# Two graph attention blocks: softmax left unnormalised in the first block, weights centred, and all operations laid out in a new order with four graphs in flight

**Profiler page.** The page is one execution under the profiler, slowest core; times in us unless marked ns, Lnnn a source line. Parts: engine busy times, 40 slices in busy tenths (PEclk is TensorE's granted clock), DMA queues, the critical chain, the costliest instruction groups (busy, mean ns, idle before and its releaser), DMA issues.

```text
span 3653.5 us, 99726 instructions
## 1 busy us (share of the span) xinstructions
PE 3304.3 (90%) x32000; PEld 2332.6 (64%) x32000; DVE 3188.9 (87%) x12483; ACT 2036.5 (56%) x7179; POOL 1468.5 (40%) x1679
## 2 busy tenths in 40 slices
PE   5999999999999999999999999999999999999997
PEld 3666666666666666666666666666666666666665
DVE  7888888888888888888888888888888888888886
ACT  2555555555555555555555555555555555555555
POOL 1443444344344434443444344334434443443343
PEclk9999999999999999999999999999999999999998
DMA  2000000000000000000000000000000000000000
GB/s 100 20 15 15 17 18 15 15 18 18 15 15 20 15 15 15 20 15 15 17 18 15 15 20 15 15 15 20 15 15 17 18 15 15 20 15 15 15 20 10
DMA packets 61775, 67.40 MB, mean 18 GB/s; under 512 B 7216, under 2 KB 61744, under 8 KB 61744
## 3 DMA queue, kind: packets, MB, share of 16 engines
q1 hardware_dynamic: 61024, 67.00, 5.7%
q10 hardware_dynamic: 720, 0.01, 0.0%
HBM read 41.83 MB, written 25.17 MB: 18 GB/s over the span
## 4 chain that ended last, share of the span: by engine, by line
PE 44%; issue 17%; DVE 14%; POOL 14%; ACT 10%; ACTq 0%; DVEq 0%; POOLq 0%; DMA 0%; SPq 0%
PE bank L1036 8%; POOL pT_lo L368 8%; PE bank L1037 8%; PE bank L1038 8%; PE bank L1097 7%; PE bank L1044 5%; POOL rstd L355 5%; PE bank L1072 5%; DVE h_nat L629 4%; DVE row L741 4%; ACT pT L505 4%; DVE h_nat L750 2%; ACT pT_hi L503 2%; ACT prob L468 2%; PE bank L1124 1%
## 5 line engine op out<-in xcount | busy, mean ns | idle before, releaser
L1036 PE MATMUL bank<-wd_hi,hT_hi 128*128 128x384 f16 x2304 | 767.7, 333 | 13.5 <-DVE wd_lo L605 11.8
L1037 PE MATMUL bank<-wd_lo,hT_hi 128*128 128x384 f16 x2304 | 766.9, 333 | 0.0
L1038 PE MATMUL bank<-wd_hi,hT_lo 128*128 128x384 f16 x2304 | 764.5, 332 | 0.0
L361 POOL TENSOR_TENSOR self_val<-self_raw,bd 128x384 f32<-128x384 f32 x256 | 256.1, 1000 | 1067.1 <-ACT self_raw L487 1067.1
L355 POOL TENSOR_TENSOR rstd<-var,half_neg 128x1 f32<-128x1 f32 x512 | 331.2, 647 | 761.8 <-DVE var L730 388.3
L453 ACT ACTIVATE hT_hi<-bank 128x384 f16<-128x384 f32 x384 | 188.6, 491 | 543.9 <-PE bank L1044 543.8
L368 POOL TENSOR_TENSOR pT_lo<-pT,pT_hi 128x512 f16<-128x512 f32 x384 | 449.5, 1171 | 67.4 <-ACT pT L505 56.7
L468 ACT ACTIVATE prob<-score_neg,top_neg 128x128 f32<-128x128 f32 x1536 | 473.8, 391 | 0.0
L788 DVE CUSTOM_DVE_ANT_0 score_neg<-bank,adj_s,scl 128x128 f32<-128x128 f32 x1536 | 447.5, 346 | 14.6 <-issue 2.4
L479 ACT ACTIVATE score_junk<-score_neg 128x128 f32<-128x128 f32 x1536 | 453.8, 304 | 2.4 <-DVE top_neg L788 2.4
L1044 PE MATMUL bank<-ident,h_nat 128*128 128x128 f32 x1152 | 203.6, 286 | 235.7 <-DVE h_nat L750 182.6
(11 more groups left out here) (154 smaller groups left out, 9729.7 us busy)
## 6 DMA issues: line engine op xcount, KB each, us to landing
x_in<-in_x SPq DMA_DIRECT2D x128, 192.0 KB, 2.4
out<-out_sb SPq DMA_DIRECT2D x128, 192.0 KB, 1.9
adj_in<-in_adj SPq DMA_DIRECT2D x128, 64.0 KB, 2.0
wd_raw<-in_w_digcn SPq DMA_DIRECT2D x6, 576.0 KB, 8.2
wm_raw<-in_w_mha SPq DMA_DIRECT2D x4, 576.0 KB, 10.9
bd<-in_b_digcn SPq DMA_DIRECT2D x6, 192.0 KB, 8.5
lnw<-in_ln_w SPq DMA_DIRECT2D x2, 192.0 KB, 8.1
lnb<-in_ln_b SPq DMA_DIRECT2D x2, 192.0 KB, 8.1
```

The costliest lines, as they stand in the source:

```text
L361: pool.tensor_tensor(self_val[l][:, :], self_raw[l][:, :], bd[:, l, SELF, :], ALU.add).then_inc(self_made[l], 1)
L1036: pe.matmul(out_ap, a_hi, b_hi, start=first, stop=False)
L1037: pe.matmul(out_ap, a_hi, b_lo, start=False, stop=False)
L1038: return pe.matmul(out_ap, a_lo, b_hi, start=False, stop=last)
```

**Starting point.**

- median of 3 runs: 3653.33 us (3649.05 to 3655.39)
- profiled execution: 3655.22 us, span 3653.5 us
- granted TensorE clock, mean: 0.983
- TensorE busy: 3304.3 us, 90%
- VectorE busy: 3188.9 us, 87%
- ScalarE busy: 2036.5 us, 56%
- GpSimd busy: 1468.5 us, 40%
- DMA: 67.40 MB, 18 GB/s on average

**Task.**

```python
def layer(h, params):                      # block 1, two layers (l = 0, 1)
    u = jnp.einsum('bid,bjd->bij', h, h) / temper
    a = jax.nn.softmax(u, axis=-1)
    delta = a * adjacency_matrix
    attn = delta / (jnp.sum(delta, axis=-1, keepdims=True) + 1e-10)
    hl = h @ wl.T + b_l
    hs = h @ ws.T + b_s
    hr = h @ wr.T + b_r
    diag_a = jnp.diagonal(attn, axis1=1, axis2=2)
    ctx = (jnp.einsum('bij,bjd->bid', attn * upper, hl) + diag_a[..., None] * hs
           + jnp.einsum('bij,bjd->bid', attn * lower, hr))
    mean = ctx.mean(-1, keepdims=True)
    var = ctx.var(-1, keepdims=True)
    o = (ctx - mean) / jnp.sqrt(var + LN_EPS) * g + beta
    return jax.nn.relu(o), None
...
q = (x @ Wq.T).reshape(B, N, 12, 32)       # block 2
k = (x @ Wk.T).reshape(B, N, 12, 32)
v = (x @ Wv.T + bv).reshape(B, N, 12, 32)
a = jnp.einsum('bnhd,bmhd->bhnm', q, k) * SCALE + encoding_bias[:, None, :, :]
a = softmax over m (a row that is all zero gives 0)
o = jnp.einsum('bhnm,bmhd->bnhd', a, v).reshape(B, N, 384) @ Wo.T + bo
...
h = jnp.maximum(_layernorm(x, axis=-1), 0.0)
x = x + block1(h, adj)
h = jnp.maximum(_layernorm(x, axis=-1), 0.0)
x = x + block2(h, adj)
```

**Change tried.**

- Block 1, layer 0 no longer subtracts a row maximum before the exponential; both layers weigh the values with the bare exponentials times the transposed adjacency. The adjacency is transposed once per graph. Layer 0 uses its exponentials as they are (its scores are symmetric), layer 1 transposes them. The division by the sum is dropped, since the layer norm cancels it; the sum is needed only for the epsilon, and comes from a column of ones beside the values (386 columns instead of 384).
- The six weights and biases of block 1 are centred ahead of the loop, so that ctx has mean zero; the variance is then a sum of squares, taken by ScalarE, in place of VectorE's statistics, and the later product with a factor is gone.
- The low halves of the probabilities go from GpSimd to VectorE, straight from PSUM, and ScalarE's second copy is dropped. The output, before a ScalarE and a GpSimd operation, is one VectorE operation.
- All splits of weights stand ahead of the loop. PSUM banks are dealt out anew, and a step now handles graphs t, t-1, t-2 and t-3.
- The order of a step is new on every engine. TensorE's is now: key projection (t-2), scores and left and right values of layer 1 (t-1), adjacency transpose (t), head scores 3 (t-2), transpose of the exponentials (t-1), first transposes (t), head scores 1 (t-2), self values of layer 1 (t-1), head scores 2 (t-2), weighted sum of layer 1 (t-1), left values and scores of layer 0 (t), probabilities times values (t-3), right and self values and weighted sum of layer 0 (t), transpose of o (t-3), head scores 0 and value projection and probability transposes 1 (t-2), transposes for attention (t-1), output projection (t-3), probability transposes 2 (t-2), query projection (t-1), transposes for layer 1 (t), probability transposes 0 (t-2).

```diff
-        u_ps = [banks[7][:, 0:128], banks[2][:, 0:128]]
-        attnT_ps = [banks[1][:, 0:128], banks[4][:, 0:128]]
-        val_ps = [(banks[6], banks[4], banks[0]), (banks[3], banks[4], banks[6])]
-        ctx_ps = [banks[5], banks[5]]
-        t_ps = [banks[3][:, 0:D], banks[5][:, 0:D], banks[3][:, 0:D]]
-        q_ps, k_ps, v_ps = banks[7], banks[1], banks[0]
-        s_ps = [banks[6], banks[0], banks[5], banks[0]]
-        pT_ps = [banks[1], banks[4], banks[0]]
-        pv_ps = banks[4][:, 0:H * (HD + 1)]
+        u_ps = [banks[7][:, 0:128], banks[1][:, 0:128]]
+        adjT_ps, expT_ps = banks[0][:, 0:128], banks[2][:, 0:128]
+        val_ps = [(banks[4], banks[1], banks[0]), (banks[6], banks[3], banks[7])]
+        ctx_ps = [banks[6], banks[5]]
+        t_ps = [banks[4][:, 0:D], banks[1][:, 0:D], banks[1][:, 0:D]]
+        q_ps, k_ps, v_ps = banks[2], banks[0], banks[0]
+        s_ps = [banks[2], banks[5], banks[7], banks[1]]
+        pT_ps = [banks[7], banks[4], banks[3]]
+        pv_ps = banks[2][:, 0:H * (HD + 1)]
         oT_ps = banks[7][:, 0:D]
-        wo_ps = banks[4][:, 0:D]
+        wo_ps = banks[6][:, 0:D]
...
-            first, last = 2, B // 2 - 1
+            first, last = 3, B // 2
...
-            def probs_lo(b, g):
-                pool.wait_ge(pT_copied, g.at(C, b + 1))
-                if g.back(1).begun():
-                    pool.wait_ge(pv_done, g.back(1).done())
-                pool.tensor_tensor(pT_lo[:, b].rearrange("p a n -> p (a n)"), pT[:, b, :],
-                                   pT_hi[:, b].rearrange("p a n -> p (a n)"), ALU.subtract).then_inc(pT_lo_made, 1)
...
+            def diagonal_adj(g):
+                pool.wait_ge(adj_loaded[g.parity], g.loads())
+                if g.back(1).begun():
+                    pool.wait_ge(diag_made[1], g.back(1).done())
+                pool.tensor_tensor(adj_diag[:, :], adj_in[:, g.parity, :], ident[:, :], ALU.mult).then_inc(adj_diag_made, 1)
...
-                act.wait_ge(soft_step[l][1], g.done())
-                act.activation(e_u[l][:, :], u_ps[l], ACT.Exp, bias=row[l][:, 1:2],
-                               scale=SCALE / H_SCALE ** 2 if l == 0 else u_scale1,
-                               accum_out=row[l][:, 2:3]).then_inc(exp_done[l], 1)
+                if l == 0:
+                    act.wait_ge(u_done[0], g.done())
+                    if g.back(1).begun():
+                        act.wait_ge(sides_made[0], g.back(1).done())
+                    ins = act.activation(e_u[0][:, :], u_ps[0], ACT.Exp, scale=SCALE / H_SCALE ** 2,
+                                         accum_out=row[0][:, 2:3])
+                else:
+                    act.wait_ge(max_step[1], g.done())
+                    ins = act.activation(e_u[1][:, :], u_ps[1], ACT.Exp, bias=row[1][:, 1:2], scale=u_scale1,
+                                         accum_out=row[1][:, 2:3])
+                ins.then_inc(exp_done[l], 1)
+            def squares_of(l, g):
+                act.wait_ge(ctx_made[l], g.done())
+                if g.back(1).begun():
+                    act.wait_ge(ctx_var_made[l], g.back(1).done())
+                act.activation(square_junk[:, :], ctx_sb[l][:, :], ACT.Square,
+                               accum_out=squares[l][:, :]).then_inc(squares_made[l], 1)
...
-                act.activation(pT[:, b, :], pT_ps[b][:, :], ACT.Copy, scale=P_SCALE).then_inc(pT_copied, 1)
...
-            for n in range(3):
+            for n in range(n_weights):
                 split_high(n)
...
-            def soft_max(l, g):
-                dve.wait_ge(u_done[l], g.done())
-                dve.tensor_reduce(row[l][:, 0:1], u_ps[l], X_AXIS, ALU.max, negate=True).then_inc(soft_step[l][0], 1)
-            def soft_max_scaled(l, g):
-                dve.wait_ge(soft_step[l][0], g.done())
-                dve.tensor_scalar(row[l][:, 1:2], row[l][:, 0:1], SCALE / H_SCALE ** 2 if l == 0 else u_scale1, None,
-                                  ALU.mult).then_inc(soft_step[l][1], 1)
-            def soft_masked(l, g):
+            def soft_max(g):
+                dve.wait_ge(u_done[1], g.done())
+                dve.tensor_reduce(row[1][:, 0:1], u_ps[1], X_AXIS, ALU.max, negate=True).then_inc(max_step[0], 1)
+            def soft_max_scaled(g):
+                dve.wait_ge(max_step[0], g.done())
+                dve.tensor_scalar(row[1][:, 1:2], row[1][:, 0:1], u_scale1, None, ALU.mult).then_inc(max_step[1], 1)
+            def adj_sides(g):
+                dve.wait_ge(adjT_done, g.done())
+                dve.tensor_tensor(side_adj[:, :, :], adjT_ps.unsqueeze(1).broadcast_to([128, 2, 128]),
+                                  side_mask[:, :, :], ALU.mult).then_inc(side_adj_made, 1)
+            def attn_sides(l, g):
+                if l == 0:
+                    dve.wait_ge(exp_done[0], g.done())
+                    dve.wait_ge(side_adj_made, g.done())
+                    weight = e_u[0][:, :]
+                else:
+                    dve.wait_ge(expT_done, g.done())
+                    weight = expT_ps
+                if g.back(1).begun():
+                    dve.wait_ge(ctx_done[l], g.back(1).done())
+                dve.tensor_tensor(sides[l][:, :, :], weight.unsqueeze(1).broadcast_to([128, 2, 128]),
+                                  side_adj[:, :, :], ALU.mult).then_inc(sides_made[l], 1)
+            def soft_diagonal(l, g):
                 dve.wait_ge(exp_done[l], g.done())
-                if l == 0:
-                    dve.wait_ge(adj_loaded[g.parity], g.loads())
-                dve.tensor_tensor_reduce(masked[l][:, :], e_u[l][:, :], adj_in[:, g.parity, :], 1.0, 0.0,
-                                         ALU.mult, ALU.add, row[l][:, 4:5]).then_inc(soft_step[l][2], 1)
-            def soft_sums(l, g):
-                dve.wait_ge(soft_step[l][2], g.done())
-                dve.scalar_tensor_tensor(row[l][:, 5:6], row[l][:, 4:5], 0.0, row[l][:, 4:5], ALU.is_equal,
-                                         ALU.add).then_inc(soft_step[l][3], 1)
-                dve.scalar_tensor_tensor(row[l][:, 6:7], row[l][:, 2:3], SUM_EPS, row[l][:, 4:5], ALU.mult,
-                                         ALU.add).then_inc(soft_step[l][4], 1)
-            def soft_inverses(l, g):
-                dve.wait_ge(soft_step[l][4], g.done())
-                dve.reciprocal(row[l][:, 7:9], row[l][:, 5:7]).then_inc(soft_step[l][5], 1)
-            def soft_attn(l, g):
-                dve.wait_ge(soft_step[l][5], g.done())
-                if g.back(1).begun():
-                    dve.wait_ge(attnT_done[l], g.back(1).done())
-                dve.tensor_scalar(attn[l][:, :], masked[l][:, :], row[l][:, 7:8], P_SCALE, ALU.mult,
-                                  ALU.mult).then_inc(soft_step[l][6], 1)
-            def soft_diagonal(l, g):
-                dve.tensor_tensor_reduce(diag_junk[l][:, :], masked[l][:, :], ident[:, :], 1.0, 0.0,
-                                         ALU.mult, ALU.add, row[l][:, 3:4]).then_inc(soft_step[l][7], 1)
-            def soft_factors(l, g):
-                dve.wait_ge(soft_step[l][7], g.done())
-                dve.tensor_tensor(row[l][:, 9:11], row[l][:, 3:5], row[l][:, 7:9], ALU.mult).then_inc(soft_step[l][8], 1)
-            def soft_factor_squared(l, g):
-                dve.wait_ge(soft_step[l][8], g.done())
-                dve.tensor_tensor(row[l][:, 11:12], row[l][:, 10:11], row[l][:, 10:11], ALU.mult).then_inc(soft_step[l][9], 1)
+                dve.wait_ge(adj_diag_made, g.done())
+                dve.tensor_tensor_reduce(diag_junk[l][:, :], e_u[l][:, :], adj_diag[:, :], 1.0, 0.0,
+                                         ALU.mult, ALU.add, row[l][:, 3:4]).then_inc(diag_made[l], 1)
+            def rest_of_total(l, g):
+                dve.wait_ge(diag_made[l], g.done())
+                dve.tensor_scalar(weighted_sum[l][:, 0:1], row[l][:, 2:3], SUM_EPS, row[l][:, 3:4], ALU.mult,
+                                  ALU.add).then_inc(total_step[l][0], 1)
+            def total(l, g):
+                dve.wait_ge(total_step[l][0], g.done())
+                dve.wait_ge(ctx_done[l], g.done())
+                dve.tensor_scalar(weighted_sum[l][:, 1:2], ctx_ps[l][:, D:D + 1], weighted_sum[l][:, 0:1], eps_l[l], ALU.add,
+                                  ALU.mult).then_inc(total_step[l][1], 1)
+            def total_squared(l, g):
+                dve.wait_ge(total_step[l][1], g.done())
+                dve.tensor_scalar(weighted_sum[l][:, 2:3], weighted_sum[l][:, 1:2], weighted_sum[l][:, 1:2], TINY, ALU.mult,
+                                  ALU.max).then_inc(total_step[l][2], 1)
...
-                dve.scalar_tensor_tensor(val[l][:, side, :], val_ps[l][w][:, 0:D], VAL_SCALE, bd[:, l, w, :],
+                dve.scalar_tensor_tensor(val[l][:, side, 0:D], val_ps[l][w][:, 0:D], VAL_SCALE, bd[:, l, w, :],
...
-            def digcn_sums(l, g):
-                dve.wait_ge(ctx_step[l][0], g.done())
```

(159 more changed lines are left out.)

651 lines of the change are left out of this document (285 added, 366 removed).

**Effect.** New time over old: 0.9083, so faster.

The changed kernel takes 3317.81 us (median of 4 runs, 3317.28 to 3318.15) against 3653.01 us for the kernel before (also four runs): a ratio of 0.9083, 95% interval 0.9068 to 0.9099.

A forecast was written before the change was run, and what follows sets the result against it. TensorE was taken to bound the loop: 128 graphs of 25.71 us work plus 0.4 us waits, plus 73 us for the present ends and 35 us added there, gave 3450 us, range 3400 to 3550.

The forecast's parts named there:

- TensorE sets the pace and idles 2.26 us per graph behind VectorE: Steady loop: of 27.97 us per graph TensorE works 25.71 and idles 2.26, waiting for VectorE's h_nat, attn and val.
- TensorE's own work stays at 25.71 us per graph: TensorE in the loop: the change leaves its work as it is, 25.71 us per graph.
- 0.4 us of waits per graph stay: TensorE in the loop: most of the 2.26 us idle per graph should go, 0.4 us is left.
- the 108 us of the sum: Both ends of the kernel after the change, outside the loop: 73 us now plus 35 us added.
- the ends cost 35 us more: Outside the loop: centring and weight splits ahead of it, and one more stage to fill and drain, add 35 us.
- VectorE is relieved by 2 to 4 us: VectorE per graph: work taken away less four wide PSUM reads added gives net relief of 2 to 4 of 24.7 us.
- The 997 ns of the factor product: VectorE in the loop: two factor products per graph, 997 ns each, counted among the work the change takes away.
- the room in the new order is 4 to 26 us between producer and user: TensorE's new order: other matmuls put 4 to 26 us between each producer and the product that waits for it.
- the way to a slower kernel: VectorE and ScalarE chained, TensorE idling 2.5 us per graph or more: 3718 us; chance of slower 0.06.

**Why the kernel got faster by more than the prediction said.**

The main cause: with the new order of the operations and the shorter list of VectorE, TensorE, which sets the pace, waits for nobody in the loop. A graph goes from 27.93 to 25.05 us, and TensorE is busy for 2000 of 2000 us where it was busy for 1838.28. The new arithmetic with the low halves on VectorE, in the old order, does not do it alone: 3502.8 us, with 1.40 us of idle time left per graph. The changed kernel takes 3317.8 us, and 3525.4 us (0.90 us idle) with three more 0.55 us statistics ahead of each variance of block 1. The new order with the old arithmetic was not run. VectorE's load alone is not the cause: with the same six statistics per graph placed where VectorE waited anyway, the kernel took 3320.4 us, with VectorE 95% busy. What counts is where an operation stands in VectorE's list.

**That TensorE sets the pace and idles 2.26 us per graph behind VectorE: right.** All of this idle time went.

**That TensorE's own work stays at 25.71 us per graph: wrong, and this is the step that failed.** The number was the busy time of the stretch divided by its graphs, taken as work that no order can shorten. It was not: the 32,000 matmuls of the changed kernel need 25.05 us per graph. 0.03 us of the difference is the length of a graph, counted as 27.97 us instead of 27.94. The other 0.63 us, some 81 us in the kernel, are what the waits bring about and the busy time covers, less what the new order costs TensorE itself:

- The clock. Before, in every fifth or sixth graph the granted clock fell to 1.2 GHz for 3.4 us, and that graph took 29.3 us instead of 27.6: 0.30 us per graph on average. After there is no such stretch in the loop, and the mean granted clock went from 0.983 to 0.995.
- The tail of a matmul. A 128x384 product lasts 326 ns in the records, whose ends are modelled, but in a full queue the next one starts after 163 ns. Around a wait for attn in the kernel before, the starts lie 0.68 us apart, 0.52 us more than that, and only 0.35 us are listed as idle:

```profile
2022.44 0.33 PE L1038 MATMUL bank<-wd_hi,hT_lo 128*128 128x384 f16 x1
2023.12 0.30 PE L1065 MATMUL bank<-ident,attn 128*128 128x128 f32 x1 [0.35 <-DVE attn L680]
```

  Measured so at all four waits of a graph, by the distance between starts, the waits cost 2.93 us where 2.26 us are listed: the tails are 0.67 us. The Trainium skill (TensorE: Matmul & The Clock Gate, "Step-by-step: what each phase is for") has the drain of one matmul overlap the fill of the next, and an isolated matmul cannot hide its drain; the starts of this trace agree.
- The order. Without clock and waits the old order would need 27.64 - 2.93 = 24.7 us per graph, an estimate from these distances; the new one needs 25.05, some 0.35 us more. Part of it is the score products, which use 32 rows: each change from other products to them and back costs about 0.19 us (205 ns between starts instead of 109 after a transpose, 145 instead of 56 behind a score product). The old order has two of the four groups of them side by side, the new one none.

**That 0.4 us of waits per graph stay: too much.** None stayed, 51 us in the sum. With 128 x 0.66 = 85 us for the busy time, and 3 us that the ends cost beyond the 108 us of the sum, that makes the 132 us between 3450 and 3318.

**That the ends cost 35 us more: right.** They went from 78 to 111 us, 33 us more. TensorE does nothing from 20 to 60 us, where VectorE centres and splits the weights.

**That VectorE is relieved by 2 to 4 us: right in size, 24.7 to 21.1 us per graph, but read wrongly.** The 997 ns of the factor product, an operation of one column, were taken for its work. They were mostly a stand behind GpSimd. In layer 0 it started 0.06 us after GpSimd's low half of the probabilities and ended 0.01 us after it (GpSimd's line, then VectorE's):

```profile
2001.42 1.15 POOL L368 TENSOR_TENSOR pT_lo<-pT,pT_hi 128x512 f16<-128x512 f32 x1
```

```profile
2001.48 1.10 DVE L741 TENSOR_TENSOR row<-rstd,row 128x1 f32<-128x1 f32 x1 [0.44 <-POOL rstd L355]
```

With the low halves alone moved to VectorE it took 0.15 us in layer 0, and still 0.89 us in layer 1, beside GpSimd's output. The normalisation ahead of block 2, 1143 ns before and 479 ns after, stood in the same way beside GpSimd's bias of the self values, which the new order puts at another time. With the arithmetic of the change in the old order and the low halves still on GpSimd the kernel took 3823.7 us, 170 us more than before, since a scaling of 612 ns then stood for 1423 ns in the middle of the chain; with the low halves on VectorE, the middle one at a fitting place, 3502.8 us. The Trainium skill (SBUF — State Buffer, "Who interferes with whom") has a VectorE operation with two inputs in SBUF contend with a GpSimd operation that reads SBUF, and the second to come blocked for the whole of the first; the records agree for such operations: the scaling took 1.50 us, the last 0.41 us of it after GpSimd's end, and 0.61 us where GpSimd did nothing. So this move matters for what leaves GpSimd, a term that the sum did not have.

**That the room in the new order is 4 to 26 us between producer and user: overstated.** It was counted in lengths of matmuls alone. In the changed kernel the low half for the query projection ends at 2007.81 us and the projection starts at 2008.43, a room of 0.62 us. With the three statistics ahead of each variance (started 0.46 us apart, 1.4 us more in all), TensorE waited 0.61 us per graph for this low half and 0.19 us for o_nat, the output of the heads. Neither comes out of the lengthened chain; both stand behind it in VectorE's list. The low half belonged to another graph, its input was ready at 2027.69 us, and it started at 2028.98. Room is what is left after the producer's own queue; the mechanism that the prediction named as the way to a slower kernel, a producer queued behind work of another graph, is real, and the new order is laid out just clear of it.

**What stays open.** The new orders of TensorE, VectorE, ScalarE and GpSimd, the banks, the fourth graph in flight and the output in one operation were not taken apart: the kernel with all the rest of the change but without these takes 185 us more than the changed one. Part of the 185 us is GpSimd's: in that kernel the normalisation ahead of block 2 still took 1.03 us beside GpSimd's bias of the self values, against 0.47 us for the same operation elsewhere, and 0.53 of the 1.40 us of idle time followed it.

**What to carry to other kernels.**

When TensorE sets the pace, count its floor from the distance between starts in a full queue, not from its busy time: here each wait also cost a drained pipeline, 0.17 us, and in two of the kernels the waits came with stretches at half clock. The floor belongs to an order: 24.7 us per graph in the old one, 25.05 us in the new one. In a kernel of in-order queues, an operation that waits for another engine holds all behind it, so the place in the list can be worth more than the operation: one read of 0.69 us moved by a few places was worth 145 us. An operation whose mean is far above that of its like on the same shape is standing behind something; look at what GpSimd does at that moment before you count it as work.

**What the runs showed of the hardware that was not expected.**

- A VectorE operation of one column, 0.15 us at the shortest, took up to 1.11 us (median 0.90) beside GpSimd operations that read SBUF, and full-width ones with two SBUF inputs took 1423 and 1455 ns instead of 612 and 549.
- In these pairs the operation that starts second is the one that gets longer: GpSimd's rstd, started 0.06 us after VectorE's scaling of ctx_sb in the kernel before, took 0.94 us instead of 0.55, while the scaling took 0.59. The sum ctx_sb, which reads one operand from SBUF and one from PSUM, took 0.61 us with or without GpSimd beside it.
- The low clock does not follow each wait. With 2.39 and 2.53 us of idle time per graph in shorter waits two kernels in the old order had no long graph at all (27.69 to 27.78 and 28.01 to 28.09 us); with 2.26 us, 1.4 of them in one wait, every fifth or sixth graph had one, and with 3.06 us, 1.76 of them in one wait, every second.
- A matmul that follows a wait shows less idle time than the wait costs: 2.26 us listed, 2.93 us by the distance between starts, at four waits per graph.
- A group of score products on 32 rows, set between products on 128 rows, costs TensorE about 0.19 us beyond its products.
- VectorE at 95% of the time costs TensorE nothing when its list is laid out for it: 3320.4 against 3317.8 us.
